# Turns of the gated recurrence in groups of four, and the last pair chunks moved between them (Trainium2, one core)

## Chip, cores and metric

The kernel runs on one core of a Trainium2 chip, in fp32. The metric is the device time of one execution in microseconds, lower is better.

## What is computed

Two RWKV-6 layers over x (2 sequences, 512 tokens, 512 channels, 32 heads of 16). Each layer mixes a token with its predecessor, projects, runs a recurrence over the tokens, normalises by head, gates, projects, and ends with a feed-forward part. Cut to what matters:

```
xxx = tanh((xa + sx * maa_x) @ maa_w1)        # 5 groups of 32
xw, xk, xv, xr, xg = xa + sx * (maa_j + xxx_j @ maa_w2_j)
w = exp(-exp(time_decay + tanh(xw @ td_w1) @ td_w2))
r, k, v, g = xr @ Wr.T, xk @ Wk.T, xv @ Wv.T, silu(xg @ Wg.T)
a = k_t (outer) v_t                           # per head, 16 x 16
out_t = r_t @ (u * a + s);  s = a + w_t * s
x = x + (groupnorm(out) * g) @ Wo.T           # then the feed-forward part
```

## The kernel before

**Tiles.** Eight tiles one after the other, four of 128 tokens for each layer, both sequences at once; channels lie on the partitions. C = 8 is 4 channel groups times 2 sequences, and an operand such as RB or KB is 128 x 1024. The stages of neighbouring tiles are interleaved: while tile n goes through its recurrence, the mixes, keys and values of tile n+1 are made. The last tile has no successor, so these parts are missing there (`nxt` false).

**The recurrence** is a scan over levels. At level i blocks of 2^i tokens are joined in pairs: the right block's r and the left block's k are scaled by decays (`scale_level` on VectorE, DVE), the other halves are copied by ScalarE (`copy_halves`). Levels 0 to 3 (blocks up to 8 tokens) are done by pair products in 17 chunks: GpSimd (POOL) makes r*k for all pairs (`products`), TensorE (PE) sums over a head with the block matrix HEAD into bank EX[c % 2] (`sum_pairs`), DVE multiplies with v and reduces (`use_pairs`, two instructions a chunk, L885 and L894). Chunks 9 to 16 are level 3. After the last one POOL adds the part to OE (the join, L286).

Levels 4, 5 and 6 (blocks of 16, 32, 64 tokens) and 7 (the state that is carried) go by matmuls, in 16 turns (TURNS, in the order of levels 4, 7, 5, 6). A turn (i, q, h) is block q of level i for half h of the 8 channel blocks. Each turn: PE multiplies keys and values of the block over its token rows into a PSUM bank (L595, `kv_pair`), DVE masks the bank to its heads and writes ST (L949; four ST buffers), and PE applies ST to r, accumulating in PO (L614, `apply_pair`). Turns of level 7 have no apply; DVE updates STATE instead (L956, L958). Turns go in pairs: the two blocks use different row groups of the array and the two banks EX[0] and EX[1]. Between them PE transposes the keys of the next level (L558), which ScalarE copies (`take_kt`), and does work of tile n+1: mixes V, R, G (L534; scaled by DVE at L840, with XA added by POOL at L242), the hidden part of the decay (L542) and three of four key column groups (L485). Which of these follows which turn stands in tables:

```
MIX_AFTER_TURN = {1: F_V, 5: F_R, 9: F_G}
DECAY_AFTER_TURN = 3
KEY_AFTER_TURN = {10: 0, 11: 1, 13: 2}
KT_AFTER_TURN = {1: 1, 5: 2, 9: 3}
```

**Order around it.** Every engine has its own program, written out by hand, and works it in order; semaphores count events. DVE, ahead of the recurrence: mix W, uses 9 and 10, mix K, use 11, level 4, uses 12 and 13, level 5, use 14, level 6, uses 15 and 16. PE: the sums 9 to 16, mixes W and K and the first key transposes between them, the carry (L642, r against STATE, after level 6), the turns, the OE matmuls (L674, which wait for the join), then the last key group, the decay (L553) and the V projection. DVE takes the finished sums from PO for the group norm (L970). POOL: products 12 to 16 with the adds of W and K, then in this order the join, the adds of mixes V, R, G, and the first 12 products of tile n+1. There are five product buffers; XM supplies two of them.

```
pe.wait_ge(s["mixed"], (m + 1) * NF)      # decay: all five adds of POOL
```

The mixes write the two banks of PM; the turns' products write EX; PT holds transposes and keys; PO the recurrence's output.

Of the kernel before, what the change touches and what calls it, by code (L numbers as in the profile page):

```python
# [27 lines left out]
F_W, F_K, F_V, F_R, F_G = range(NF)  # L28
# [6 lines left out]
def build(nc, x_in, vec_in, maa1_in, maa2_in, dec1_in, dec2_in, sq_in, st_in, const_in, out):  # L35
# [6 lines left out]
    with ctx:  # L42
# [6 lines left out]
        def sem(name):  # L49
            return ctx.enter_context(nc.semaphore(name))  # L50
# [46 lines left out]
        NST = 4  # L97
# [7 lines left out]

        WOFF = [2 * U - (2 * U >> i) for i in range(LEVELS + 1)]
# [33 lines left out]
        NPAIR = NTURN // 2  # L140
        APPLIED = [sum(u[0] != LEVELS for u in TURNS[t % 2:t + 1:2]) for t in range(NTURN)]
        NAPPLY = APPLIED[-1]
# [3 lines left out]
        MIX_AFTER_PRODUCT = [12, 15]  # L146
        MIX_AFTER_SUM = [10, 12]
        MIX_AFTER_USE = [9, 11]

        MIX_AFTER_TURN = {1: F_V, 5: F_R, 9: F_G}  # L150
        DECAY_AFTER_TURN = 3
        KEY_AFTER_TURN = {10: 0, 11: 1, 13: 2}
        NEXT_K_AT = 13
        SCALE4_AT = 12
        EARLY = CH_END[2]
        KT_AFTER_TURN = {1: 1, 5: 2, 9: 3}
# [6 lines left out]
        def kt_rows(j, c):  # L163
            return KTS[j % 2][:, c * P:(c + 1) * P]

        def half_rows(t, h):
# [9 lines left out]
            vt_ready vt_copied kt_ready kt_copied kv_ready_0 kv_ready_1 kv_masked carry_used applied_0 applied_1 state_done  # L176
# [4 lines left out]
        w_loaded = {k: sem("loaded_" + k) for k in SQW}  # L181
        block = ctx.enter_context(nc.Block())
# [121 lines left out]
        def _(act):  # L304
# [81 lines left out]
            def take_kt(n, j):  # L386

                scale = LMASK if ORDER[j] == 4 else 1.0
                if j > 1:

                    act.wait_ge(s["kv_ready_0"], n * NPAIR + FIRST_TURN[j - 1] // 2)
                    act.wait_ge(s["kv_ready_1"], n * NPAIR + FIRST_TURN[j - 1] // 2)
                for h in range(2):
                    act.wait_ge(s["kt_ready"], n * 2 * len(ORDER) + 2 * j + h + 1)
                    nc.scalar.activation(KTS[j % 2][:, h * BANK:(h + 1) * BANK], PT[:, h * BANK:(h + 1) * BANK], ACT.Copy, scale=scale).then_inc(s["kt_copied"], 1)

            def tile(n, l, tau, ln, lp, opens, t0p):
# [80 lines left out]
        def _(pe):  # L478
# [88 lines left out]
            def sum_pairs(n, lo, hi):  # L567
                for c in range(lo, hi):
                    i = CHUNKS[c][0]
                    pe.wait_ge(s["product_ready"], n * NCH + c + 1)  # L570
                    if c >= 2:

                        pe.wait_ge(s["pairs_used"], n * NCH + c - 1)
                    if i < 0:
                        for j in range(2):
                            last = nc.tensor.matmul(EX[c % 2][:, j * BT:(j + 1) * BT], HEADU[:, 2 * c + j, :],
                                                    PR[BUFFER[c]][:, j * BT:(j + 1) * BT], start=True, stop=True)
                    else:
                        last = nc.tensor.matmul(EX[c % 2][:, :], HEAD, PR[BUFFER[c]][:, :], start=True, stop=True)  # L579
                    last.then_inc(s["pairs_summed"], 1)  # L580

            def kv_pair(n, t):

                rows = []
                for d in range(2):
                    i, q, h = TURNS[t + d]
                    rows.append((0, P) if i == LEVELS else (2 * (1 << i) * q, max(1 << i, DM)))
                    if t >= 2:

                        pe.wait_ge(s["kv_masked"], n * NTURN + t + d - 1)  # L590
                for j in range(C // 2):
                    for d, (lo, wide) in enumerate(rows):
                        i, q, h = TURNS[t + d]
                        c = h * (C // 2) + j
                        last = nc.tensor.matmul(EX[(NCH + t + d) % 2][:, j * P:(j + 1) * P], kt_rows(ORDER.index(i), c)[lo:lo + wide, :],  # L595
                                                VT[lo:lo + wide, c, :], start=True, stop=True)
                        if j == C // 2 - 1:
                            last.then_inc(s["kv_ready_1" if d else "kv_ready_0"], 1)

            def apply_pair(n, t):  # L600

                if TURNS[t][0] == LEVELS:
                    return
                if t == 0:
                    pe.wait_ge(s["left_cleared"], n + 1)
                pe.wait_ge(s["kv_masked"], n * NTURN + t + 2)
                for j in range(C // 2):
                    for d in range(2):
                        i, q, h = TURNS[t + d]
# [4 lines left out]
                        last = nc.tensor.matmul(PO[lo:lo + wide, c * P:(c + 1) * P], RB[i % 4][:, c * T + lo:c * T + lo + wide],  # L614
                                                ST[(t + d) % NST][:, j, :], start=False, stop=False, skip_group_check=True)
                        if j == C // 2 - 1:
                            last.then_inc(s["applied_1" if d else "applied_0"], 1)

            def tile(n, l, tau, ln, lp, opens, t0p):
# [9 lines left out]
                sum_pairs(n, at, NEXT_K_AT)  # L629
# [6 lines left out]
                sum_pairs(n, NEXT_K_AT, NCH)  # L636
# [8 lines left out]
                for t in range(NTURN):  # L645
                    if t < 2:

                        pe.wait_ge(s["pairs_used"], (n + 1) * NCH - 1 + t)
                    j = ORDER.index(TURNS[t][0])
                    if t - FIRST_TURN[j] < 2:  # L650
                        pe.wait_ge(s["kt_copied"], n * 2 * len(ORDER) + 2 * j + t - FIRST_TURN[j] + 1)
                    if t % 2:
                        kv_pair(n, t - 1)
                    if t in KT_AFTER_TURN:

                        jn = KT_AFTER_TURN[t]
                        for h in range(2):
                            pe.wait_ge(s["kt_copied"], n * 2 * len(ORDER) + 2 * jn)
                            transposes(KB[ORDER[jn] % 3], h, s["kt_ready"])
                    if t >= 3 and t % 2:  # L660
                        apply_pair(n, t - 3)
                    if nxt and t in MIX_AFTER_TURN:
                        mix(m, MIX_AFTER_TURN[t])
                    if nxt and t == DECAY_AFTER_TURN:
                        decay_hidden(m)
                    if nxt and t in KEY_AFTER_TURN:
                        pe.wait_ge(s["kt_copied"], (n + 1) * 2 * len(ORDER))
                        project(m, ln, F_K, "Wk", PT, "k_ready", (KEY_AFTER_TURN[t],))
                apply_pair(n, NTURN - 2)


# [5 lines left out]
                if nxt:  # L677
                    project(m, ln, F_K, "Wk", PT, "k_ready", range(len(KEY_AFTER_TURN), G))
# [84 lines left out]
        def _(dve):  # L763
# [158 lines left out]
            def tile(n, l, tau, ln, lp, opens, t0p):  # L922
# [11 lines left out]
                use_pairs(n, at, SCALE4_AT)  # L934
                scale_level(n, 4)
                use_pairs(n, SCALE4_AT, NCH - 3)
                scale_level(n, 5)
                use_pairs(n, NCH - 3, NCH - 2)
                scale_level(n, 6)
                use_pairs(n, NCH - 2, NCH)  # L940
# [3 lines left out]
                for t, (i, q, h) in enumerate(TURNS):  # L944
                    dve.wait_ge(s["kv_ready_1" if t % 2 else "kv_ready_0"], n * NPAIR + t // 2 + 1)
                    if t >= NST:

                        dve.wait_ge(s["applied_1" if t % 2 else "applied_0"], n * NAPPLY + APPLIED[t - NST])
                    nc.vector.tensor_tensor(ST[t % NST][:, :, :], EX[(NCH + t) % 2][:, :].rearrange("p (c j) -> p c j", c=C // 2), hmask, ALU.mult).then_inc(s["kv_masked"], 1)  # L949
# [192 lines left out]
```

## Time and profile before

| | us |
|---|---|
| median of 3 runs | 1156.2 (1156.09 to 1157.65) |
| the profiled execution, its own time | 1160.73 |
| its span, first to last instruction | 1158.9 |
| PE busy | 1025.8 (89%) |
| DVE busy | 688.2 (59%) |
| ScalarE busy | 306.8 (26%) |
| POOL busy | 297.5 (26%) |

The span is that of one execution taken by the hardware profiler; the rest of its time lies around the span. Busy times say how full an engine is over the whole span, and not which engine sets the end in a stretch. PEclk is the granted clock of PE as a share of 2.4 GHz. "Idle before" in a timeline is the engine's idle time ahead of that row, with what ended it. A row of PE with x16 holds 16 matmul instructions, two for each fp32 matmul of the program.

### The profile page before, as it was taken

What the parts mean: (1) busy time and instruction counts of PE and PEld (TensorE: products, weight loads), DVE (VectorE), ACT (ScalarE), POOL (GpSimd) and SP (SyncE); (2) the same over time, 40 slices, a digit from 0 to 9 for tenths busy, and PEclk for the clock granted to TensorE, in tenths of its full rate; (3) what the DMA queues carried; (4) which work ended last, traced back from release to release, by engine and by line L of the source; (5) the groups of instructions that cost most, each with busy time, mean ns of one, the idle gap of its engine ahead of it and who ended that gap; (6) DMA issues with size and microseconds to landing.
All of it is one profiled execution on the core that took longest, in us unless ns stands there. A gap on an engine that the chain in (4) does not pass through costs nothing.

```text
span 1158.9 us, 13936 instructions
## 1 busy us (share of the span) xinstructions
PE 1025.8 (89%) x5232; PEld 712.0 (61%) x5232; DVE 688.2 (59%) x1135; ACT 306.8 (26%) x470; POOL 297.5 (26%) x196
## 2 busy tenths in 40 slices
PE   4977899998999799998999899998999989997747
PEld 2763586646775387745776377754877458764624
DVE  3248644856557863868458744667538685478440
ACT  1132104421233114322134212422143310541111
POOL 0334210542014420433114410234204241143000
PEclk9788699988999899998999879996999989999868
DMA  9100000000000003100012100000000000000000
GB/s 362 42 0 1 1 1 1 1 0 0 0 0 0 1 1 105 73 1 1 1 37 73 36 1 1 1 1 18 0 0 0 18 1 1 1 1 19 1 1 18
DMA packets 4768, 23.74 MB, mean 20 GB/s; under 512 B 560, under 2 KB 1200, under 8 KB 2544
## 3 DMA queue, kind: packets, MB, share of 16 engines
q1 hardware_dynamic: 4720, 23.08, 5.4%
q8 instruction: 32, 0.52, 0.2%
q14 instruction: 16, 0.13, 0.0%
HBM read 20.98 MB, written 2.10 MB: 20 GB/s over the span
## 4 chain that ended last, share of the span: by engine, by line
PE 59%; DVE 26%; issue 12%; ACT 2%; DVEq 0%; DMA 0%; POOLq 0%; POOL 0%; SPq 0%
PE PT L485 10%; PE PO L494 8%; PE EX L595 6%; PE PM L534 5%; PE EX L579 5%; PE PM L494 4%; PE PO L614 4%; DVE KB L867 3%; PE PM L485 3%; DVE QB L885 3%; PE PT L558 3%; DVE RD L894 2%; DVE MX L818 2%; DVE MX L840 2%; DVE RB L865 2%
## 5 line engine op out<-in xcount | busy, mean ns | idle before, releaser
L949 DVE TENSOR_TENSOR ST<-EX,CONST 128x512 f32<-128x512 f32 x128 | 83.0, 685 | 102.2 <-PE EX L595 101.9
L242 POOL TENSOR_TENSOR MX<-MX,XA 128x1024 f32<-128x1024 f32 x40 | 86.9, 2174 | 206.7 <-DVE MX L840 206.7
L270 POOL TENSOR_TENSOR PR<-RB,KB 128x512 f32<-128x512 f32 x80 | 110.2, 1391 | 113.7 <-DVE WT L869 63.0
L579 PE MATMUL EX<-PR,CONST 128*128 128x512 f32 x160 | 94.7, 688 | 39.0 <-DVE QB L885 25.8
L885 DVE TENSOR_TENSOR QB<-EX,VB 128x512 f32<-128x512 f32 x112 | 76.9, 687 | 63.4 <-PE EX L579 61.0
L264 POOL TENSOR_TENSOR PR<-RB,KB 128x512 f32<-128x512 f32 x16 | 23.3, 1474 | 306.2 <-ACT RB L354 306.2
L840 DVE SCALAR_TENSOR_TENSOR MX<-PM,VEC,SX 128x256 f32<-128x256 f32 x160 | 68.2, 478 | 48.9 <-PE PM L534 46.4
L579 PEld LDWEIGHTS EX<-PR,CONST 128*128 128x128 f32 x160 | 29.7, 211 | 77.9 <-issue 44.2
L534 PE MATMUL PM<-TH,MAA 32*128 32x256 f32 x256 | 73.3, 431 | 1.6 <-ACT THB L329 0.7
L894 DVE TENSOR_REDUCE RD<-QB 128x64 f32<-128x512 f32 (+2 forms) x104 | 71.3, 686 | 3.6
L614 PE MATMUL PO<-ST,RB 128*32 128x128 f32 (+1 forms) x896 | 69.8, 284 | 1.1 <-DVE ST L949 1.1
L579 PE MATMUL EX<-XM,CONST 128*128 128x512 f32 x80 | 53.9, 762 | 18.8 <-DVE QB L885 18.7
L865 DVE TENSOR_TENSOR RB<-RB,WT 128x512 f32<-128x512 f32 x56 | 52.7, 941 | 29.8 <-ACT RB L354 24.2
L485 PE MATMUL PT<-MX,Wv 128*128 128x256 f32 x256 | 62.4, 406 | 8.4 <-ACT KB L337 8.4
L595 PE MATMUL EX<-VT,SQ 32*128 32x128 f32 x768 | 65.3, 298 | 4.0 <-DVE ST L949 3.2
L534 PEld LDWEIGHTS PM<-TH,MAA 32*128 32x128 f32 x256 | 50.4, 207 | 25.3 <-issue 16.0
L485 PE MATMUL PO<-MX,Wfk 128*128 128x256 f32 x256 | 60.8, 394 | 4.2 <-DVE MX L818 4.2
L485 PE MATMUL PT<-MX,Wk 128*128 128x256 f32 x256 | 64.1, 396 | 0.0
L595 PEld LDWEIGHTS EX<-VT,SQ 32*128 32x128 f32 x768 | 54.8, 200 | 14.1 <-issue 9.5
L485 PEld LDWEIGHTS PT<-MX,Wv 128*128 128x128 f32 x256 | 51.5, 204 | 19.3 <-issue 6.9
L494 PE MATMUL PO<-Wo,XM 128*128 128x512 f32 x128 | 59.1, 616 | 3.3 <-DVE XM L985 3.3
L614 PEld LDWEIGHTS PO<-ST,RB 128*32 128x32 f32 (+1 forms) x896 | 53.9, 117 | 10.7 <-DVE ST L949 4.8
(116 smaller groups left out, 1723.7 us busy)
## 6 DMA issues: line engine op xcount, KB each, us to landing
Wk<-squares SPq DMA_DIRECT2D x2, 1024.0 KB, 7.6
Wv<-squares SPq DMA_DIRECT2D x2, 1024.0 KB, 7.4
Wr<-squares SPq DMA_DIRECT2D x2, 1024.0 KB, 8.5
Wg<-squares SPq DMA_DIRECT2D x2, 1024.0 KB, 9.5
Wo<-squares SPq DMA_DIRECT2D x2, 1024.0 KB, 11.8
Wfk<-squares SPq DMA_DIRECT2D x2, 1024.0 KB, 12.5
Wfr<-squares SPq DMA_DIRECT2D x2, 1024.0 KB, 13.3
Wfv<-squares SPq DMA_DIRECT2D x2, 1024.0 KB, 14.2
```

What stands on the lines that cost most here:

```text
L242: nc.gpsimd.tensor_tensor(mx[:, :, :, :], mx[:, :, :, :], XA[:, :, :, 1:T + 1], ALU.add).then_inc(s["mixed"], 1)
L270: nc.gpsimd.tensor_tensor(o[:, :].rearrange("p (k t s) -> p k t s", t=h, s=h), r.unsqueeze(3).broadcast_to(shape), k.unsqueeze(2).broadcas ...
L485: last = nc.tensor.matmul(out_ps[:, go * BT:(go + 1) * BT], w[:, gi, go * P:(go + 1) * P], rhs[:, gi * BT:(gi + 1) * BT], start=(gi == 0), ...
L494: last = nc.tensor.matmul(out_ps[:, b * E:(b + 1) * E], lhs[:, g * BT + b * T:g * BT + (b + 1) * T], w[:, g, :], start=(g == 0), stop=(g = ...
L534: last = nc.tensor.matmul(PM[:, g * BT:(g + 1) * BT], w2[:, g * P:(g + 1) * P], th, start=True, stop=True)
L579: last = nc.tensor.matmul(EX[c % 2][:, :], HEAD, PR[BUFFER[c]][:, :], start=True, stop=True)
L595: last = nc.tensor.matmul(EX[(NCH + t + d) % 2][:, j * P:(j + 1) * P], kt_rows(ORDER.index(i), c)[lo:lo + wide, :], VT[lo:lo + wide, c, :] ...
L614: last = nc.tensor.matmul(PO[lo:lo + wide, c * P:(c + 1) * P], RB[i % 4][:, c * T + lo:c * T + lo + wide], ST[(t + d) % NST][:, j, :], sta ...
L840: last = nc.vector.scalar_tensor_tensor(out=mx[:, g, :, :], in0=PM[:, g * BT:(g + 1) * BT].rearrange("p (b t) -> p b t", b=B), scalar=VEC[ ...
L885: nc.vector.tensor_tensor(out[:, :].rearrange("p (k t s) -> p k t s", t=h, s=h), EX[c % 2][:, :].rearrange("p (k t s) -> p k t s", t=h, s= ...
L894: chain(nc.vector.tensor_reduce(out=part[:, k0:k0 + nb, :], in_=QB[:, :].rearrange("p (k t s) -> p k t s", t=h, s=h), axis=AX.X, op=ALU.add))
L949: nc.vector.tensor_tensor(ST[t % NST][:, :, :], EX[(NCH + t) % 2][:, :].rearrange("p (c j) -> p c j", c=C // 2), hmask, ALU.mult).then_inc ...
```

## The change

Level 4 has four blocks. Its turns now go four at a time: four row groups of the array, and four banks, EX[0], EX[1] and the two banks of PM. As these turns hold PM, mixes V, R and G come behind them. Chunks 12 to 16 are no longer summed and used ahead of the level scalings and the carry, but between turns. POOL's adds of mixes W and K come after products 14 and 17 instead of 12 and 15; the rest of POOL's program is as it was. PE's order of the recurrence is written out instead of driven by tables. The core of the diff:

```diff
+        KV_BANKS = [EX[0][:, :], EX[1][:, :], PM[:, 0:BANK], PM[:, BANK:2 * BANK]]
-            for q in range(0, blocks, 2):
-                TURNS += [(i, q + d, h) for h in range(2) for d in range(min(2, blocks))]
+            step = min(blocks, 4)
+            TURNS += [(i, q, h) for h in range(2) for q in range(step)]
+        GROUP = [t % 4 if t < QUADS else t % 2 for t in range(NTURN)]
...
-        MIX_AFTER_PRODUCT = [12, 15]
+        MIX_AFTER_PRODUCT = [14, 17]
         MIX_AFTER_SUM = [10, 12]
-        MIX_AFTER_USE = [9, 11]
+        MIX_AFTER_USE = [9, 12]
+        MIX_AFTER_MASK = {9: F_V, 11: F_R, 13: F_G}
+        LATE = 12
+        LATE_AFTER_MASK = {9: (12, 14), 13: (14, 16), 15: (16, 17)}
...
 sum_pairs:
-                    if c >= 2:
+                    if masked is not None:
+                        pe.wait_ge(s["kv_masked"], n * NTURN + masked + c % 2 + 1)
+                    elif c >= 2:
                         pe.wait_ge(s["pairs_used"], n * NCH + c - 1)
...
 PE, after the carry:
+                pe.wait_ge(s["pairs_used"], n * NCH + LATE)
+                    pe.wait_ge(s["mix_scaled"], m * 2 * NF + 2 * F_K + 2)
+                state_products(n, (0, 1, 2, 3))
+                turn_k(n, 1)
+                apply(n, (0, 1, 2, 3))
+                pe.wait_ge(s["kv_masked"], n * NTURN + 4)
+                state_products(n, (4, 5, 6, 7))
+                pe.wait_ge(s["kv_masked"], n * NTURN + 6)
+                state_products(n, (8, 9))
+                turn_k(n, 2)
+                apply(n, (4, 5, 6, 7))
+                    mix(m, F_V)
+                sum_pairs(n, 12, 14, masked=8)
+                    decay_hidden(m)
+                pe.wait_ge(s["pairs_used"], n * NCH + 14)
+                state_products(n, (10, 11))
+                turn_k(n, 3)
+                    mix(m, F_R)
+                pe.wait_ge(s["kv_masked"], n * NTURN + 12)
+                state_products(n, (12, 13))
+                apply(n, (10, 11))
+                    key_columns(m, ln, (0,))
+                sum_pairs(n, 14, 16, masked=12)
+                    mix(m, F_G)
+                apply(n, (12, 13))
+                pe.wait_ge(s["pairs_used"], n * NCH + 16)
+                state_products(n, (14, 15))
+                    key_columns(m, ln, (1,))
+                sum_pairs(n, 16, 17, masked=14)
+                apply(n, (14, 15))
+                    key_columns(m, ln, (2,))
...
 DVE, ahead of the masks (uses 9 to 11 stand before):
+                for i in range(PAIR_LEVELS, LEVELS):
+                    scale_level(n, i)
...
 DVE, mask of turn t:
+                    dve.wait_ge(kv_ready[GROUP[t]], n * KV_TILE[GROUP[t]] + KV_COUNT[t])
+                    if t >= NST and TURNS[t - NST][0] != LEVELS:
+                        dve.wait_ge(applied[GROUP[t - NST]], n * APPLY_TILE[GROUP[t - NST]] + APPLY_COUNT[t - NST])
+                    nc.vector.tensor_tensor(ST[t % NST][:, :, :], KV_BANKS[GROUP[t]].rearrange("p (c j) -> p c j", c=C // 2), hmask, ALU.mult).then_inc(s["kv_masked"], 1)
+                    if nxt and t in MIX_AFTER_MASK:
+                        scale_mix(m, ln, MIX_AFTER_MASK[t])
+                    if t in LATE_AFTER_MASK:
+                        use_pairs(n, *LATE_AFTER_MASK[t])
```

On ScalarE, `take_kt(n, 2)` now stands ahead of the tanh of the decay's hidden part, and `take_kt` waits for the products of the level before in each of the four groups.

## Rows read from the trace of the kernel before

**Rows 1.** The page: its first line, busy times by engine, chain by engine.
```profile
span 1158.9 us, 13936 instructions
...
PE 1025.8 (89%) x5232; PEld 712.0 (61%) x5232; DVE 688.2 (59%) x1135; ACT 306.8 (26%) x470; POOL 297.5 (26%) x196
...
PE 59%; DVE 26%; issue 12%; ACT 2%; DVEq 0%; DMA 0%; POOLq 0%; POOL 0%; SPq 0%
```

**Rows 2.** Windows (us, busy us and instructions by engine, PEclk, DMA): two recurrences, two half-clock stretches.
```profile
134.40:170.20 35.80, 35.39 (x288) 28.16 (x288) 17.94 (x32) 3.75 (x7) 6.52 (x3) 0.86 0.00 1
...
538.00:569.00 31.00, 30.55 (x288) 24.89 (x288) 17.89 (x32) 3.63 (x7) 7.12 (x4) 1.00 0.01 2
...
263.90:274.20 10.30, 8.63 (x28) 5.33 (x30) 7.62 (x14) 1.15 (x2) 1.25 (x1) 0.50 0.00 0
...
526.70:533.60 6.90, 4.85 (x6) 1.63 (x6) 6.69 (x11) 2.82 (x5) 0.82 (x1) 0.51 0.00 0
```

**Rows 3.** The page's costliest group: line, engine, names, shapes, count, busy, mean, idle before.
```profile
L949 DVE TENSOR_TENSOR ST<-EX,CONST 128x512 f32<-128x512 f32 x128 | 83.0, 685 | 102.2 <-PE EX L595 101.9
```

**Rows 4.** Timeline of DVE ahead of the fourth recurrence: start, length, instructions, idle before.
```profile
520.15 1.66 DVE L840 SCALAR_TENSOR_TENSOR MX<-PM,VEC,SX 128x256 f32<-128x256 f32 x4 [0.27 <-PE PM L534]
521.73 0.68 DVE L885 TENSOR_TENSOR QB<-EX,VB 128x512 f32<-128x512 f32 x1
...
523.16 1.97 DVE L865 TENSOR_TENSOR RB<-RB,WT 128x512 f32<-128x512 f32 x1
525.05 1.55 DVE L867 TENSOR_TENSOR KB<-KB,WT 128x512 f32<-128x512 f32 x1
526.52 1.05 DVE L869 TENSOR_TENSOR WT<-WT 128x32 f32<-128x32 f32 x1
...
534.32 0.16 DVE L869 TENSOR_TENSOR WT<-WT 128x8 f32<-128x8 f32 x1
```

**Rows 5.** Timeline of PE around the same recurrence.
```profile
521.77 1.04 PE L558 MATMUL PT<-CONST,KB 128*128 128x128 f32 x8
...
528.32 3.75 PE L579 MATMUL EX<-PR,CONST 128*128 128x512 f32 x4 [4.65 <-DVE QB L885]
...
534.58 2.02 PE L642 MATMUL PO<-STATE,RB 128*128 128x128 f32 x16 [0.45 <-issue]
536.78 1.16 PE L595 MATMUL EX<-VT,SQ 32*128 32x128 f32 x16 [0.18 <-issue]
...
549.75 1.07 PE L614 MATMUL PO<-ST,RB 128*32 128x128 f32 x16
551.18 2.02 PE L595 MATMUL EX<-VT,KT 128*128 128x128 f32 x16 [0.37 <-DVE ST L949]
...
556.92 1.99 PE L485 MATMUL PT<-MX,Wk 128*128 128x256 f32 x8
...
569.08 1.96 PE L614 MATMUL PO<-ST,RB 128*64 128x128 f32 x16 [0.16 <-DVE ST L949]
570.97 2.05 PE L674 MATMUL PO<-CONST,OE 128*128 128x128 f32 x16
...
577.83 8.86 PE L485 MATMUL PT<-MX,Wv 128*128 128x256 f32 x32 [1.16 <-ACT KB L337]
```

**Rows 6.** Timeline of POOL in that tile.
```profile
522.41 2.17 POOL L242 TENSOR_TENSOR MX<-MX,XA 128x1024 f32<-128x1024 f32 x1
...
537.32 1.27 POOL L286 TENSOR_TENSOR OE<-OE,RD 128x512 f32<-128x512 f32 x1 [9.80 <-DVE RD L891]
```

**Rows 7.** Timeline of PE: mix and products at once.
```profile
540.08 0.37 PE L534 MATMUL PM<-TH,MAA 32*128 32x256 f32 x1
540.08 0.39 PE L595 MATMUL EX<-VT,SQ 32*128 32x128 f32 x4
```

**Rows 8.** Timeline of DVE: a mask and its state update.
```profile
553.02 0.69 DVE L949 TENSOR_TENSOR ST<-EX,CONST 128x512 f32<-128x512 f32 x1 [1.98 <-PE EX L595]
...
554.34 0.69 DVE L958 TENSOR_TENSOR STATE<-STATE,ST 128x512 f32<-128x512 f32 x1
```

More of the change, by code:

```diff
@@ L136, in build @@
             blocks = 1 if i == LEVELS else T // (2 << i)
-            for q in range(0, blocks, 2):
-                TURNS += [(i, q + d, h) for h in range(2) for d in range(min(2, blocks))]
+            step = min(blocks, 4)
+            TURNS += [(i, q, h) for h in range(2) for q in range(step)]
         NTURN = len(TURNS)
-        NPAIR = NTURN // 2
-        APPLIED = [sum(u[0] != LEVELS for u in TURNS[t % 2:t + 1:2]) for t in range(NTURN)]
-        NAPPLY = APPLIED[-1]
+        QUADS = 2 * (T // (2 << PAIR_LEVELS))
+        GROUP = [t % 4 if t < QUADS else t % 2 for t in range(NTURN)]
+        KV_COUNT = [GROUP[:t + 1].count(GROUP[t]) for t in range(NTURN)]
+        KV_TILE = [GROUP.count(r) for r in range(4)]
+        APPLY_GROUP = [GROUP[t] if TURNS[t][0] != LEVELS else None for t in range(NTURN)]
+        APPLY_COUNT = [APPLY_GROUP[:t + 1].count(GROUP[t]) for t in range(NTURN)]
+        APPLY_TILE = [APPLY_GROUP.count(r) for r in range(4)]
         FIRST_TURN = [[u[0] for u in TURNS].index(i) for i in ORDER]
         AHEAD = 12
-        MIX_AFTER_PRODUCT = [12, 15]
+        MIX_AFTER_PRODUCT = [14, 17]
         MIX_AFTER_SUM = [10, 12]
-        MIX_AFTER_USE = [9, 11]
[L150 to L154, printed above, removed]
+        MIX_AFTER_USE = [9, 12]
+        MIX_AFTER_MASK = {9: F_V, 11: F_R, 13: F_G}
+        LATE = 12
+        LATE_AFTER_MASK = {9: (12, 14), 13: (14, 16), 15: (16, 17)}
+        NKEY = 3
         EARLY = CH_END[2]
-        KT_AFTER_TURN = {1: 1, 5: 2, 9: 3}
         PR += [flat(XM)[:, h * BANK:(h + 1) * BANK] for h in range(2)]
@@ L181, in build @@
         w_loaded = {k: sem("loaded_" + k) for k in SQW}
+        kv_ready = [s[f"kv_ready_{r}"] for r in range(4)]
+        applied = [s[f"applied_{r}"] for r in range(4)]
         block = ctx.enter_context(nc.Block())
@@ L389, in take_kt @@
                 if j > 1:
-                    act.wait_ge(s["kv_ready_0"], n * NPAIR + FIRST_TURN[j - 1] // 2)
-                    act.wait_ge(s["kv_ready_1"], n * NPAIR + FIRST_TURN[j - 1] // 2)
+                    for r in range(4):
+                        before = GROUP[:FIRST_TURN[j - 1]].count(r)
+                        if before:
+                            act.wait_ge(kv_ready[r], n * KV_TILE[r] + before)
                 for h in range(2):
@@ L405, in tile @@
                 take_kt(n, 1)
+                take_kt(n, 2)
                 if nxt:
                     decay_hidden_tanh(m)
-                for j in range(2, len(ORDER)):
-                    take_kt(n, j)
+                take_kt(n, 3)
                 act.wait_ge(s["gcentred"], n + 1)
@@ L580, in sum_pairs, with state_products, apply @@
                     last.then_inc(s["pairs_summed"], 1)
[L582 to L590, printed above, removed]
+            def state_products(n, turns):
                 for j in range(C // 2):
-                    for d, (lo, wide) in enumerate(rows):
-                        i, q, h = TURNS[t + d]
+                    for t in turns:
+                        i, q, h = TURNS[t]
+                        lo, wide = (0, P) if i == LEVELS else (2 * (1 << i) * q, max(1 << i, DM))
                         c = h * (C // 2) + j
-                        last = nc.tensor.matmul(EX[(NCH + t + d) % 2][:, j * P:(j + 1) * P], kt_rows(ORDER.index(i), c)[lo:lo + wide, :],
+                        last = nc.tensor.matmul(KV_BANKS[GROUP[t]][:, j * P:(j + 1) * P], kt_rows(ORDER.index(i), c)[lo:lo + wide, :],
                                                 VT[lo:lo + wide, c, :], start=True, stop=True)
                         if j == C // 2 - 1:
[L598 to L606, printed above, removed]
+                            last.then_inc(kv_ready[GROUP[t]], 1)
+            def apply(n, turns):
+                pe.wait_ge(s["kv_masked"], n * NTURN + turns[-1] + 1)
                 for j in range(C // 2):
-                    for d in range(2):
-                        i, q, h = TURNS[t + d]
+                    for t in turns:
+                        i, q, h = TURNS[t]
                         c = h * (C // 2) + j
@@ L614, in apply_pair, with turn_k, key_columns @@
                         last = nc.tensor.matmul(PO[lo:lo + wide, c * P:(c + 1) * P], RB[i % 4][:, c * T + lo:c * T + lo + wide],
-                                                ST[(t + d) % NST][:, j, :], start=False, stop=False, skip_group_check=True)
+                                                ST[t % NST][:, j, :], start=False, stop=False, skip_group_check=True)
                         if j == C // 2 - 1:
-                            last.then_inc(s["applied_1" if d else "applied_0"], 1)
+                            last.then_inc(applied[GROUP[t]], 1)
+            def turn_k(n, j):
+                for h in range(2):
+                    pe.wait_ge(s["kt_copied"], n * 2 * len(ORDER) + 2 * j)
+                    transposes(KB[ORDER[j] % 3], h, s["kt_ready"])
+            def key_columns(m, l, groups):
+                pe.wait_ge(s["kt_copied"], m * 2 * len(ORDER))
+                project(m, l, F_K, "Wk", PT, "k_ready", groups)
             def tile(n, l, tau, ln, lp, opens, t0p):
@@ L644, in tile @@
                 last.then_inc(s["carry_used"], 1)
[L645 to L668, printed above, removed]
@@ new lines, in tile @@
+                state_products(n, (4, 5, 6, 7))
+                pe.wait_ge(s["kv_masked"], n * NTURN + 6)
+                pe.wait_ge(s["kt_copied"], n * 2 * len(ORDER) + 4)
+                state_products(n, (8, 9))
+                turn_k(n, 2)
+                apply(n, (4, 5, 6, 7))
+                if nxt:
+                    pe.wait_ge(s["kv_masked"], n * NTURN + 8)
+                    mix(m, F_V)
+                sum_pairs(n, 12, 14, masked=8)
+                if nxt:
+                    decay_hidden(m)
@@ L672, in tile @@
+                if nxt:
+                    mix(m, F_G)
+                apply(n, (12, 13))
+                pe.wait_ge(s["pairs_used"], n * NCH + 16)
+                pe.wait_ge(s["kt_copied"], (n + 1) * 2 * len(ORDER))
+                state_products(n, (14, 15))
+                if nxt:
+                    key_columns(m, ln, (1,))
+                sum_pairs(n, 16, 17, masked=14)
+                apply(n, (14, 15))
+                if nxt:
+                    key_columns(m, ln, (2,))
                 pe.wait_ge(s["pairs_joined"], n + 1)
@@ L677, in tile @@
                 if nxt:
-                    project(m, ln, F_K, "Wk", PT, "k_ready", range(len(KEY_AFTER_TURN), G))
+                    project(m, ln, F_K, "Wk", PT, "k_ready", range(NKEY, G))
                     decay(m)
```

26 lines of the change are left out of this document (8 added, 18 removed).

## Prediction, made before the changed kernel was run

> **What bounds the kernel now.** The page first: TensorE (PE) is busy 1025.8 of 1158.9 us, and the chain that ended last runs 59% through PE and 26% through VectorE (DVE) [rows 1]. So one asks stretch by stretch which of the two ends last. A tile (there are eight) takes some 131 us at full clock. I follow the fourth, whose recurrence begins at 538.0 us. The windows over the recurrences come next [rows 2]: from 538.00 to 569.00 PE is busy 30.55 of 31.00 us and DVE only 17.89. The recurrence is a PE stretch; DVE's 102.2 us of idle time before its masks are waits for PE [rows 3], and cost nothing. Ahead of it the picture turns round. On DVE's timeline [rows 4] the last mix, the pair uses and the three level scalings follow without a gap up to 534.48; PE waits 4.65 us for a use at 528.32 and starts the carry at 534.58 [rows 5]. So the stretch before the carry is DVE's, the recurrence PE's, and the change moves work from the first into the second.
>
> **Before the carry.** Mix K (520.15) and use 11 (521.73 to 523.16, so 1.43 for a use's multiply and reduce) change places [rows 4], so level 4 starts where it did, near 523.0. The two uses between level 4 and 5, one between 5 and 6, and the two after 6 go away. Level 4 took 1.97 + 1.55 + 1.05 because POOL worked on the same SBUF tiles [rows 4, 6]. POOL made products 12 to 14 up to 522.41 [rows 6]; with 12 and 13 moved ahead of its add of mix W, where it was idle, it makes 14 to 16 in that time (buffers are free once sum 11 is done), so only its add of mix K (2.17) overlaps: level 4 ends at 525.8, level 5 at 527.1; level 6 needs ScalarE's clearing and two copies (1.6 after level 4), so it runs 527.45 to 528.8. The carry starts at 528.9 for 534.58: **5.6 us earlier**. PE then has nothing from 521.8 to 528.9. Mixes W and K, ScalarE's key copies and the first transposes are hidden under this DVE stretch, and so are POOL's adds of W and K moved behind products 14 and 17, as their users come after the recurrence starts.
>
> **Price of a quad.** A pair of 32-row state products takes 1.16 us, 1.09 to the next instruction [rows 5]. No four groups run together before, but at 540.08 four product matmuls and a mix matmul of a third row group are issued in 0.22 us, the pace of the products alone [rows 7]. Low end: four groups cost as much as two (1.09, apply 1.00). High end: as two pairs. I take the low end, nearest to rows 7; it saves 2 x (1.09 + 1.00) = 4.2 us of PE a tile, and the high end puts 4.2 back. By the Trainium skill (TensorE: Matmul & The Clock Gate, Measured speedup vs the span model) four row groups gain 3.07 times, not 4, an estimate of some 0.3 us more a quad or apply, so +1.1 a tile and +9 in all; the trace shows full pace for three groups only.
>
> **The recurrence, laid out from those prices** (carry 2.02 from 528.9; masks 0.60 each; transposes 1.02; mix 1.92; decay hidden as a mix; key column 1.92; sum 0.88; [rows 5, 8]):
> (a) Quad 1 at 531.15 to 532.25, transposes to 533.3. The apply needs all four masks: 532.35 + 4 x 0.60 = 534.8. PE idle 1.6.
> (b) Apply to 535.9, quad 2 to 537.05. Turns 8 and 9 write banks 0 and 1, so wait for masks 4 and 5: 538.5. Idle 1.5.
> (c) Turns 8, 9 (2.02), transposes, apply of quad 2: 542.5. Mask 8 writes the ST buffer of turn 4, so DVE is held until 542.55, with nothing else in its queue. Masks with state updates 2 x 2.06 [rows 8], mix V 1.66: 548.4. PE meanwhile does mix V and sums 12, 13, to 546.4, waits 1.3 for half of mix V, decay hidden (from 547.7) to 549.6.
> (d) Turns 10, 11 wait for use 13's multiply, queued on DVE behind mix V: 550.65, idle 1.05. Then PE is dense: products 1.09, transposes 1.02, mix R 1.92, products 1.09, apply 1.00, key 1.92, sums 1.8, mix G 1.92, apply 1.00: 563.3.
> (e) Turns 14, 15 wait for use 15, behind the scaling of mix G: 565.45. Idle 2.15.
> (f) Products 2.02, key 1.92, sum 16 0.9, apply 1.96, key 1.92: 574.2; the last use and POOL's join (1.27, [rows 6]) end at 573.3, hidden. The OE matmuls 2.0: wkv is complete at **576.2 for 573.0, +3.2**.
> Check by work: to the 37 us that PE does in this stretch now, the sums add 4.4 and the quads save 4.2; the idle time of 8 us is what is new, against well under 1.
> (g) POOL's program has the join in front of its adds of mixes V, R, G, and the join now waits for chunk 16. Before they ran inside the recurrence (the join at 537.32, [rows 6]). Now: 573.3 + 3 x 2.17 = 579.8. Queued on PE behind that wait are the decay and the V projection, which waited only for the key copy (577.83, [rows 5]). The decay takes as long as a mix, ends at 581.85, and V starts then: **+4.0 a tile**. Seven tiles have a successor: +28.
> (h) The last tile has no mixes, keys or decay; the same walk gives 34.5 us from its first product to wkv where 30.8 were, less the 5.6: -1.9.
>
> **The clock.** From 526.70 to 533.60 the granted clock is 0.51, half of 2.4 GHz, after 4.6 us without a matmul, and it is over before the carry; in the second and sixth tile it lasts from 263.90 to 274.20 [rows 2]. With 7.1 us of idle PE and the carry at 528.9, carry and quad 1 fall into it. Carry at half clock took 3.77 against 2.02. Third, fourth and seventh tile: +1.75, and about 1 for the quad, 2.8 each; second and sixth, where the carry is slow already, 1.5 each; first and fifth, half clock there already (35.80 for 31.00 us [rows 2]), 0, bounds -3 to +5. Sum +11; bounds of the whole: 0, if the clock returns before 529, and +24, if all five tiles behave as the first (5 x 4.8).
>
> **Sum.** 28 - 2 + 11 = +37 on the profiled execution's 1160.7; that one stands 4.5 above the median of 1156.2, so 1193 for the median. About 0.2%, 2.3 us, is what a measurement of this kernel can tell from no change.
>
> **Rivals.**
> 1. Faster: DVE's late uses are hidden in time in which DVE was idle anyway. For it: DVE has 13 us free in each recurrence [rows 2] and the moved work is 7.2. It decides at (a) to (e): PE's 8.0 us of idle a tile must fall below 4.0. With none of it and no clock loss: 7 x (4.0 - 8.0) - 2 = -30, 1126. Against: DVE's free time lies between turns, each of which waits for the other engine. Chance 0.14.
> 2. Quads run like two pairs (banks or row groups collide): 8 x up to 4.2, 1193 to 1227. Against: rows 7. Chance 0.12.
> 3. Half clock through every recurrence, as in the first tile: 1193 - 11 + 24 = 1206. Chance 0.15.
> 4. PE follows the new order but the moved uses replace equal waits: no change, 1156. The carry's 5.6 us and the added wait would have to cancel by accident. Chance 0.03.
> The masks: the Trainium skill (TensorEngine Tiling (Array Packing), PSUM Bottleneck) warns that tiling speeds TensorE up but not PSUM's evacuation, which may become the bound. It speaks against this change; the row has a mask at 0.60 us, so four take 2.4 against 1.09 of a quad. By the rule the gain of 4.2 is partly given back; steps (a) and (b), from rows alone, give back 3.1 of it.
> The forecast itself 0.56. Together: faster 0.14, same 0.03, slower 0.83. The range, 1156 to 1224, leaves out rival 1 and the far end of rival 2.
>
> **What would show it.** Right: carry 5 to 6 us nearer to mix K; the span from carry to the first group-norm reduce some 9 us longer; DVE's mask 8 idle on an apply (L614's successor); POOL's adds of V, R, G back to back after the join; the decay matmuls waiting for POOL; half clock on the carry. Wrong: PE busy over 95% in the recurrence (rival 1), quads over 1.5 us at full clock (rival 2), V starting straight after the key copy (step g).

## The result and the profile after

The changed kernel takes 1207.4 us median (1204.3 to 1211.6, 4 runs) against 1156.1 (1155.0 to 1157.7): ratio 1.045, 95% interval 1.041 to 1.049. It is slower, by 51 us where 37 were forecast. The profiled execution took 1211.6 us, with a span of 1209.8.

From the page one learns only that PE is busy for a smaller share (89% before, [rows 1]):

```profile
span 1209.8 us, 13819 instructions
...
PE 1007.8 (83%) x5232; PEld 703.9 (58%) x5232; DVE 683.2 (56%) x1135; ACT 307.1 (25%) x470; POOL 294.4 (24%) x196
```

The timeline of PE in the fourth tile shows the steps of the walk (start, length, instructions, idle time before; [rows 5] of before):

```profile
535.28 3.78 PE L542 MATMUL PM<-TH,MAA 32*128 32x256 f32 x8
538.99 1.97 PE L566 MATMUL PT<-CONST,KB 128*128 128x128 f32 x8
546.52 3.71 PE L651 MATMUL PO<-STATE,RB 128*128 128x128 f32 x16 [5.56 <-DVE WT L898]
...
551.26 1.10 PE L566 MATMUL PT<-CONST,KB 128*128 128x128 f32 x8
554.04 1.08 PE L615 MATMUL PO<-ST,RB 128*32 128x128 f32 x32 [1.69 <-DVE ST L973]
...
557.59 2.05 PE L600 MATMUL EX<-VT,KT 128*128 128x128 f32 x16 [1.36 <-DVE ST L973]
...
566.73 1.91 PE L550 MATMUL PM<-MX,DEC 128*64 128x256 f32 x8 [1.14 <-DVE MX L869]
569.47 1.16 PE L600 MATMUL EX<-VT,SQ 32*128 32x128 f32 x16 [0.82 <-DVE QB L914]
...
583.28 2.99 PE L600 MATMUL EX<-VT,KT 64*128 64x128 f32 x16 [2.01 <-DVE QB L914]
586.20 3.78 PE L493 MATMUL PT<-MX,Wk 128*128 128x256 f32 x8
589.77 1.64 PE L590 MATMUL EX<-XM,CONST 128*128 128x512 f32 x2
...
595.07 1.95 PE L703 MATMUL PO<-CONST,OE 128*128 128x128 f32 x16
...
600.63 3.21 PE L561 MATMUL PM<-THB,LOWB 64*128 64x256 f32 x8 [1.89 <-POOL MX L248]
```

Seven idle times stand in the brackets. Ahead of the carry 5.56 us; then 1.69 for the four masks, 1.36 for masks 4 and 5, 1.14 for mix V, 0.82 for use 13, 2.01 for use 15. The last five make 7.0 us, where the same five in the walk make 7.6. In the seven tiles with a successor they come to 7.0 to 7.9 us. The 1.89 us ahead of the decay is a wait for POOL's adds. The quad is quick: its four groups are issued together, 32 instructions from 550.15 to 551.33.

```profile
550.15 0.38 PE L600 MATMUL EX<-VT,SQ 32*128 32x128 f32 x2
550.17 0.38 PE L600 MATMUL PM<-VT,SQ 32*128 32x128 f32 x2
...
551.05 0.28 PE L600 MATMUL PM<-VT,SQ 32*128 32x128 f32 x2
```

DVE's timeline: mix K is late because PE makes it at half clock (535.28, 3.78 us for 1.99), level 4's KB row takes 2.66 us beside POOL's add of mix K, mask 8 waits for an apply, mix G for PE.

```profile
539.10 0.88 DVE L869 SCALAR_TENSOR_TENSOR MX<-PM,VEC,SX 128x256 f32<-128x256 f32 x2 [0.74 <-PE PM L542]
...
540.49 2.66 DVE L896 TENSOR_TENSOR KB<-KB,WT 128x512 f32<-128x512 f32 x1
...
561.61 0.69 DVE L973 TENSOR_TENSOR ST<-EX,CONST 128x512 f32<-128x512 f32 x1 [2.88 <-PE PO L615]
...
579.52 1.67 DVE L869 SCALAR_TENSOR_TENSOR MX<-PM,VEC,SX 128x256 f32<-128x256 f32 x4 [3.83 <-PE PM L542]
```

POOL, with the add of mix K, and with the join and the three other adds back to back:

```profile
540.06 2.54 POOL L248 TENSOR_TENSOR MX<-MX,XA 128x1024 f32<-128x1024 f32 x1 [2.17 <-DVE MX L869]
...
592.94 1.26 POOL L292 TENSOR_TENSOR OE<-OE,RD 128x512 f32<-128x512 f32 x1 [50.34 <-DVE RD L920]
594.16 6.42 POOL L248 TENSOR_TENSOR MX<-MX,XA 128x1024 f32<-128x1024 f32 x3
```

The windows show the half clock (columns as in [rows 2]; the granted clock is the sixth entry behind the length). The three stretches are the one ahead of the carry (533.0 to 546.5), the whole recurrence, and its end, right after the idle time of 2.01 us:

```profile
533.00:546.50 13.50, 7.65 (x18) 4.57 (x19) 11.38 (x19) 4.19 (x7) 7.43 (x5) 0.50 0.00 1
546.50:597.00 50.50, 43.46 (x363) 33.67 (x364) 24.46 (x42) 3.63 (x7) 4.06 (x3) 0.90 0.00 1
583.20:591.30 8.10, 8.02 (x26) 5.89 (x26) 2.00 (x4) 0.00 (x0) 0.00 (x0) 0.58 0.01 2
```

**The books.** Each profile was cut at three marks a tile: start of the carry, end of the OE matmuls (wkv complete), start of the V projection. Sums over all tiles, us:

```
                       before    after   difference   forecast
up to the carries       743.1    709.1      -34.0        -44.8
carry to wkv            319.9    397.1      +77.2        +76.7
wkv to V (seven)         34.0     42.0       +8.0         +5.6
last wkv to the end      61.9     61.6       -0.3          0
sum                    1158.9   1209.8      +50.9        +37.5
```

(Up to the carries: the first carry's start and the stretches from V to the next carry. Forecast: 8 x -5.6; 7 x 8.8 + 3.7 + the 11.4 us of clock; 7 x 0.8, the difference of its +4.0 and +3.2.) So 11 of the 13 us that the forecast missed lie ahead of the carries, 2 behind wkv. That the middle row fits to 0.5 us is luck. The first and fifth tile take 51.4 and 51.3 us where the forecast comes to 54.4, and the last takes 42.4 for 36.6; the other five are within 1 us of it. In the last tile the carry runs at half clock, PE waits 9.2 us behind it, and from the longest of these waits on it has half clock again (0.50 from 1126.9 to 1137.1):

```profile
1105.83 3.75 PE L651 MATMUL PO<-STATE,RB 128*128 128x128 f32 x16 [6.69 <-DVE WT L898]
...
1127.40 2.08 PE L600 MATMUL EX<-VT,SQ 32*128 32x128 f32 x16 [2.31 <-DVE QB L914]
```

### The profile page after: what moved, and what is told of

It reads as the page before. It is cut to its first block and busy times, and to the rows that moved or that the text cites. A ratio compares the mean times of both kernels' runs of the same rounds, so it can differ in the third digit from the quotient of the medians.

```text
span 1209.8 us, 13819 instructions
## 1 busy us (share of the span) xinstructions
PE 1007.8 (83%) x5232; PEld 703.9 (58%) x5232; DVE 683.2 (56%) x1135; ACT 307.1 (25%) x470; POOL 294.4 (24%) x196
## 5 line engine op out<-in xcount | busy, mean ns | idle before, releaser
L973 DVE TENSOR_TENSOR ST<-EX,CONST 128x512 f32<-128x512 f32 x96 | 62.5, 686 | 107.6 <-PE EX L600 84.2
L292 POOL TENSOR_TENSOR OE<-OE,RD 128x512 f32<-128x512 f32 x8 | 10.0, 1255 | 398.0 <-DVE RD L920 398.0
L590 PE MATMUL EX<-PR,CONST 128*128 128x512 f32 x160 | 85.8, 636 | 16.3 <-DVE RD L914 6.4
L493 PE MATMUL PT<-MX,Wk 128*128 128x256 f32 x256 | 75.9, 450 | 0.0
L651 PE MATMUL PO<-STATE,RB 128*128 128x128 f32 x128 | 29.6, 425 | 50.1 <-DVE WT L898 50.1
L493 PEld LDWEIGHTS PT<-MX,Wk 128*128 128x128 f32 x256 | 55.1, 225 | 13.1 <-issue 4.8
L600 PE MATMUL EX<-VT,KT 128*128 128x128 f32 (+1 forms) x256 | 40.6, 322 | 26.4 <-DVE QB L914 14.8
L894 DVE TENSOR_TENSOR RB<-RB,WT 128x512 f32<-128x512 f32 x56 | 45.6, 814 | 30.0 <-ACT RB L360 24.5
L615 PE MATMUL PO<-ST,RB 128*32 128x128 f32 (+1 forms) x896 | 51.0, 278 | 12.9 <-DVE ST L973 12.9
L896 DVE TENSOR_TENSOR KB<-KB,WT 128x512 f32<-128x512 f32 x56 | 61.7, 1102 | 0.0
L420 ACT ACTIVATE SQ<-XM 128x1024 f32<-128x1024 f32 x8 | 8.5, 1057 | 209.5 <-DVE XM L998 209.5
```

The lines of the kernel that those rows point to most:

```text
L493: last = nc.tensor.matmul(out_ps[:, go * BT:(go + 1) * BT], w[:, gi, go * P:(go + 1) * P], rhs[:, gi * BT:(gi + 1) * BT], start=(gi == 0), ...
L600: last = nc.tensor.matmul(KV_BANKS[GROUP[t]][:, j * P:(j + 1) * P], kt_rows(ORDER.index(i), c)[lo:lo + wide, :], VT[lo:lo + wide, c, :], s ...
L896: step(nc.vector.tensor_tensor(halves(KB[(i + 1) % 3][:, :], h)[0], halves(KB[i % 3][:, :], h)[0], wr.unsqueeze(2).broadcast_to([P, nk, h] ...
L973: nc.vector.tensor_tensor(ST[t % NST][:, :, :], KV_BANKS[GROUP[t]].rearrange("p (c j) -> p c j", c=C // 2), hmask, ALU.mult).then_inc(s["k ...
```

## Experiments

Ratios below are to the kernel before, on the same chip; its median was 1159.0 in the first four runs, 1156.5 in the next four and 1156.4 in the last three. For the changed kernel it was 1156.1. So differences between medians of these groups are good to 2 or 3 us only. Half-clock time is the sum of a profile's stretches at 1.2 GHz; it includes the first 2 us after the last instruction.

**Quads without late chunks** (`a_quads_only`).

```diff
-        LATE_AFTER_MASK = {9: (12, 14), 13: (14, 16), 15: (16, 17)}
+        LATE_AFTER_MASK = {}
...
+                sum_pairs(n, 13, NCH)
```

Sums, uses, level scalings and POOL's adds of W and K are back in the order of before; the mixes V, R and G stay behind the quads.

> The quads alone, with the mixes behind them; all 17 chunks are used ahead of the turns again. My theory: four masks in a row and the mixes behind the quads cost about what the quads save. Walked from the carry: idle 1.6 and 1.5 us at the masks and 3.2 us ahead of the decay's hidden part, 7 less than the 4.2 us saved leaves about 2.9 us a tile, so some 1176 us (1160 to 1190). Rival, the quads pay in full and only the late chunks cost: 8 x 4.2 less than before, 1122 us.

1187.4 us, ratio 1.024 (1.018 to 1.031). The change's own order of mixes and masks costs time even with the late chunks left where they were. The waits are where the walk had them, and the decay's hidden part runs at half clock behind its own wait:

```profile
549.11 1.08 PE L615 MATMUL PO<-ST,RB 128*32 128x128 f32 x32 [1.69 <-DVE ST L977]
...
561.80 3.65 PE L550 MATMUL PM<-MX,DEC 128*64 128x256 f32 x8 [3.29 <-DVE MX L868]
```

From carry to wkv the fourth tile takes 42.1 us for 38.4, 3.7 more where 2.9 were expected; 3.65 for 1.94 us in the second row is half clock. Over the whole profile half clock lasts 249 us for 187 before, and the median is 11 us above the 1176 expected, still within 1160 to 1190. The rival that quads pay in full falls in this order of the work.

**Late chunks without quads** (`a_late_only`).

```diff
-        GROUP = [t % 4 if t < QUADS else t % 2 for t in range(NTURN)]
+        GROUP = [t % 2 for t in range(NTURN)]
...
-                state_products(n, (0, 1, 2, 3))
+                state_products(n, (0, 1))
```

> The late chunks alone: turns in pairs again in two banks, mixes and chunks 12 to 16 at the same turns as in the changed kernel. My theory: the pairs take 4.2 us more of PE, but the waits for four masks go, and turns 8 and 9 end only 0.4 us later on VectorE, so within 5 us of the changed kernel, 1207 to 1213. Rival, the quads are what costs: 1180 or less. Rival, the quads pay in full beside the late chunks: 1207 + 8 x 4.2, 1240.

1228.1 us, ratio 1.063 (1.057 to 1.069): above my range of 1207 to 1213. By the profiles it is 12 us longer than the changed kernel (1221.7 for 1209.8), by the medians 20. I had one place wrong. With pairs, each waits for the masks of the last:

```profile
564.02 1.16 PE L600 MATMUL EX<-VT,SQ 32*128 32x128 f32 x16 [0.42 <-DVE ST L979]
...
566.55 1.16 PE L600 MATMUL EX<-VT,SQ 32*128 32x128 f32 x16 [0.38 <-DVE ST L979]
...
571.62 2.05 PE L600 MATMUL EX<-VT,KT 128*128 128x128 f32 x16 [0.38 <-DVE ST L979]
```

A pair takes 2.53 us from start to start, and turns 8 and 9 begin 10.8 us after the first product (560.84); with quads it is 7.4 (550.15 to 557.59). Mask 8, though, is not held by an apply here, so that DVE's chain is only 1.2 us later. From carry to wkv the fourth tile takes 51.7 us for 50.5. So quads gave 1.2 us of their 4.2 there. The 12 us of the profiles make 1.5 a tile, but almost half of them lie in the fifth tile, which ran 26 us at half clock for 11; the medians make 2.6, give or take 1. The half with the moved chunks costs more than the half with the quads (ratio 1.063 for 1.024). Both have the mixes behind level 4, so what that order costs by itself is not separated.

**Four mends of one wait each**, all on the changed kernel.

```diff
 POOL (b_pool_order): the join behind the adds
-                pool.wait_ge(s["part_ready"], n + 1)
...
                 add_mix(m, f)
+                pool.wait_ge(s["part_ready"], n + 1)
 PE (b_mixg_early)
                 apply(n, (10, 11))
                 if nxt:
+                    mix(m, F_G)
                     key_columns(m, ln, (0,))
                 sum_pairs(n, 14, 16, masked=12)
-                if nxt:
-                    mix(m, F_G)
 PE (b_early_quad)
+                state_products(n, (0, 1, 2, 3))
                 for c in range(C):
                     last = nc.tensor.matmul(PO[:, c * P:(c + 1) * P], RB[LEVELS % 4][:, c * T:(c + 1) * T], STATE[:, c, :],
...
-                state_products(n, (0, 1, 2, 3))
 DVE (b_free_st): turns 8 and 9
-                    nc.vector.tensor_tensor(ST[t % NST][:, :, :], KV_BANKS[GROUP[t]]...
+                    nc.vector.tensor_tensor(ST_OF(t), KV_BANKS[GROUP[t]]...
```

The waits that go with them move too: with the first quad those for its banks and keys, with the buffer those of the later masks.

> The changed kernel with POOL's adds of mixes V, R, G ahead of the join. If PE's decay waits for POOL as step (g) says, the wait of 1.9 us ahead of the decay goes and V follows the key copy: 7 x 1.8, about 1195, and a little less if half clock goes with it. If VectorE's and ScalarE's chain of the group norm sets that point anyway: 1207.

1200.5 us, ratio 1.036 (1.030 to 1.042). Decay and V follow at once, and from wkv to V it is 34.0 us in all, the figure of before, for 42.0. That is step (g), shown; 1.1 us a tile, not 1.8, since the expectation took the wait and the half-clock decay of this one tile for all.

```profile
599.35 1.99 PE L561 MATMUL PM<-THB,LOWB 64*128 64x256 f32 x8
602.50 7.17 PE L493 MATMUL PT<-MX,Wv 128*128 128x256 f32 x32 [1.16 <-ACT KB L343]
```

> The changed kernel with mix G ahead of the first key column and of sums 14 and 15. VectorE then scales it while PE works, and turns 14 and 15 wait under 0.5 us where they waited 2.0: at least 7 x 1.6, 1196. If that idle time is also what brings half clock at the end of the recurrence (products 2.99 us, key column 3.78, sum 1.64 where 2.05, 1.92, 0.9 are full speed), another 3.4 a tile goes: about 1175. Rival, VectorE's uses are late anyway: 1207.

1175.8 us, ratio 1.016 (1.010 to 1.022): the larger of the two gains expected, to 1175. The same products at the end of the recurrence wait 0.37 us for 2.01 and run at full clock, 2.05 us for 2.99:

```profile
571.25 2.05 PE L600 MATMUL EX<-VT,KT 64*128 64x128 f32 x16 [0.37 <-DVE QB L913]
573.22 1.99 PE L493 MATMUL PT<-MX,Wk 128*128 128x256 f32 x8
```

Carry to wkv goes from 397.1 to 364.7, some 4.7 us for each tile with a successor: 1.6 of idle time and some 3 of half clock. Of the four waits taken up here this is the largest loss, and two thirds of it is clock.

> The changed kernel with the first quad ahead of the carry instead of behind it. It runs while VectorE scales levels 4 to 6, so the masks 0 to 3 run beside the carry and the transposes, and both the quad (1.1 us) and the idle time of 1.7 us at the first apply leave the path: 8 x 2.8, about 1185, less if PE's shorter gap ahead of the carry keeps the clock up. If that gap were set by something else than the order (keys copied late, banks not free): 1207.

1186.7 us, ratio 1.024 (1.020 to 1.029), as expected (1185). The carry and the transposes run beside the masks, and the apply (546.63) has no idle time before it:

```profile
541.45 3.76 PE L656 MATMUL PO<-STATE,RB 128*128 128x128 f32 x16 [5.26 <-DVE WT L898]
545.00 1.71 PE L566 MATMUL PT<-CONST,KB 128*128 128x128 f32 x8
546.63 1.08 PE L615 MATMUL PO<-ST,RB 128*32 128x128 f32 x32
```

> The changed kernel with the masked products of turns 8 and 9 in a buffer of their own (the level 7 tile of r, free after the carry), so that they don't wait for the apply of turn 4. If that wait holds VectorE's chain, as step (c) says, masks 8 and 9, mix V, uses 12 and 13 and turns 10 and 11 come 2 us earlier: 8 x 2.0, about 1191. If PE's mix V and sums bound that stretch: 1207.

1203.0 us, ratio 1.039 (1.034 to 1.043): a gain of 4, where 16 were expected. Mask 8 no longer waits for the apply (its idle time is 0.72 for 2.88):

```profile
563.63 0.69 DVE L977 TENSOR_TENSOR RB<-EX,CONST 128x512 f32<-128x512 f32 x1 [0.72 <-PE EX L603]
```

Carry to wkv falls by 14.9 in all, 5.4 of it in the last tile. The fourth gains the 2.0 us of the walk, the seven with a successor 1.4 on average. Up to the carries it takes 713.6 for 709.1, and the half-clock time of the whole profile rises from 256 to 272 us. The wait went as expected, and more half clock goes with a smaller gain; why the clock fell more often was not settled.

**The clock by itself** (`b_fill_carry`).

```diff
+                        pe.wait_ge(s["tiles_done"], n + 1)
+                        for c in range(2):
+                            nc.tensor.matmul(PO[:, 0:2 * P], IDENT, CONST[:, 0:2 * P], start=True, stop=True)
...
+                for c in range(10):
+                    nc.tensor.matmul(PO[:, 0:2 * P], IDENT, CONST[:, 0:2 * P], start=True, stop=True)
```

> The changed kernel with idle matmuls added in PE's gaps ahead of the carry: 2 ahead of sum 11 and 10 behind the transposes, 0.48 us each at full clock, into the output bank before the carry overwrites it. Nothing else changes. If half clock there is what made the gain ahead of the carry 0.6 to 7 us too small and the carry 3.7 us long, the carry goes back to 2.0 and mix K to 1.9: 2 to 3 us a tile, 1185 to 1192. If the clock isn't the cause, or the added matmuls delay the carry at half clock (4.8 us more): 1207 to 1240.

1191.7 us, ratio 1.029 (1.025 to 1.033). Work that nothing needs makes the kernel 16 us faster. Up to the carries it takes 697.5 for 709.1: 45.6 less than before, where the prediction had 44.8 (5.6 a tile; the tiles range from 2.3 to 7.2). Half-clock time falls from 256 to 139 us. The carry is not yet at full speed in this tile (3.20 for 2.02), so part of the half clock stays:

```profile
533.55 4.48 PE L654 MATMUL PO<-CONST 128*128 128x256 f32 x20
541.38 3.20 PE L659 MATMUL PO<-STATE,RB 128*128 128x128 f32 x16 [3.35 <-DVE WT L906]
```

**All mends together, and two questions to it.** `c_all` has the four mends; `d_all_fill` adds the idle matmuls (2 and 8); `d_all_pairs` goes back to pairs with the mends kept; `d_before_fill` puts idle matmuls into the kernel before.

```diff
 d_before_fill, PE
+                sum_pairs(n, NEXT_K_AT, NEXT_K_AT + 1)
+                for c in range(8):
+                    nc.tensor.matmul(PO[:, 0:2 * P], IDENT, CONST[:, 0:2 * P], start=True, stop=True)
+                sum_pairs(n, NEXT_K_AT + 1, NCH - 1)
+                for c in range(2):
+                    nc.tensor.matmul(PO[:, 0:2 * P], IDENT, CONST[:, 0:2 * P], start=True, stop=True)
-                sum_pairs(n, NEXT_K_AT, NCH)
+                sum_pairs(n, NCH - 1, NCH)
```

> The changed kernel with four mends at once: POOL's adds ahead of the join, mix G earlier, the first quad ahead of the carry, turns 8 and 9 in a buffer of their own. If the waits named in the walk are the whole loss they add up: 1207 less 12, 30, 22 and 16, about 1127. If they overlap or the moved vector work itself is the loss, it stays above the kernel before, 1156.

1128.7 us, ratio 0.975 (0.971 to 0.979): faster than the kernel before. By themselves the mends gained 7, 32, 21 and 4 us, 64 in all; together 79. By the spans of the profiles it is 9, 35, 24 and 9 us, 77 in all, and 86 together. So the losses add up, and a little more; where the surplus comes from was not taken apart. Carry to wkv is 40.9 in the fourth tile, 2.5 above the 38.4 of before, while the carry still starts some 5 us sooner.

> The version with the four mends, with idle matmuls in PE's gaps ahead of the carry (2 ahead of sum 11, 8 between the first quad and the carry). There the quad and the carry still run at half clock: carry 3.75 for 2.02, transposes 1.57 for 1.04. If full clock comes back before the carry: 2 us a tile less, 1110 to 1116 for 1129. If the added matmuls run at half clock themselves and hold the carry up: 1129 to 1145.

1109.1 us, ratio 0.957 (0.953 to 0.962): a little better than expected. The carry is back at 2.02 us:

```profile
502.56 3.72 PE L662 MATMUL PO<-CONST 128*128 128x256 f32 x16
507.89 2.02 PE L667 MATMUL PO<-STATE,RB 128*128 128x128 f32 x16 [1.61 <-DVE WT L908]
509.75 1.04 PE L569 MATMUL PT<-CONST,KB 128*128 128x128 f32 x8
510.72 1.08 PE L618 MATMUL PO<-ST,RB 128*32 128x128 f32 x32
```

> The version with the four mends, but level 4 in pairs and two banks, the first pair ahead of the carry. It shows what quads are worth once the waits behind them are mended. In the changed kernel they were worth 1.5 us a tile of the 4.2 that they save on PE (12 us by the profiles), as the turns wait for masks in either form. If that holds: 1129 plus 12, about 1141. If quads pay in full where PE is dense: 8 x 4.2, about 1162.

1156.5 us (10 runs), ratio 0.999 (0.997 to 1.001): 28 us above the version with quads, between the two numbers expected (12 and 33 above) and nearer to the second. In the fourth tile carry to wkv is 44.5 for 40.9, so quads now give 3.6 of their 4.2 us, where they gave 1.2. Over all tiles the profiles have 31 us from carry to wkv for 12. The medians say it less clearly, 3.5 us a tile for 2.6, which their spread does not part. So what quads are worth seems to hang on the waits around them.

> The kernel before, with 8 idle matmuls in PE's gap behind sum 13 and 2 ahead of sum 16, so that the clock's part is seen without the change. Half clock there costs 6.5 us in the first and fifth tile (recurrence 35.8 for 31.0, carry 3.8 for 2.0) and 1.8 in the second and sixth: 1140 if all of it comes back. If the clock falls all the same, or the added matmuls hold the sums up: 1156 to 1165.

1146.3 us, ratio 0.990 (0.985 to 0.994): 10 us, where 16 were hoped for. The first recurrence runs at full clock, 38.3 us from carry to wkv for 45.6, but the stretches ahead of the carries grow by 6.8 us in all. The added matmuls do not hold the sums up: behind them DVE is as little idle as before. In the fourth tile the half clock now falls on mix K, and DVE waits for it there:

```profile
515.29 0.88 DVE L847 SCALAR_TENSOR_TENSOR MX<-PM,VEC,SX 128x256 f32<-128x256 f32 x2 [2.10 <-PE PM L534]
```

So 1.0% was had by idle matmuls alone; the best version, with the mends and idle matmuls, has 4.3%, and the mends without them 2.5%.

## Why the prediction came out as it did

- **The carry 5.6 us earlier.** The order of work was right, the size not: 34.0 us gained for 44.8. The step took mix K and level 4 at full clock. In the first and last tile hardly anything was left (+1.3 and -1.2 in those two stretches). With idle matmuls the gain is 45.6, so in the sum the missing 11 us are clock. One smaller part: level 4 took 3.4 us where the step had 2.8. Its KB row took 2.66 us beside POOL's add, and that add works on MX and XA. So the slowing does not need POOL to work on the same tiles, as the prediction has it; it goes with POOL working at the same time.
- **Price of a quad.** Right: 32 instructions in 1.18 us at full clock, for 16 in 1.16 of a pair. By the figure of the Trainium skill (TensorE: Matmul & The Clock Gate, Measured speedup vs the span model) a quad was estimated at 0.3 us more; this trace has 0.02 for these short fp32 matmuls, and the measurement decides. What the price is set against was not quite right. At 538.89 mix V and a pair, 3.0 us of work, take 2.07 together [rows 5], so the kernel before paid less than 1.09 for two of its four pairs. The changed kernel gains the same way at mix R and turns 12 and 13 (571.58 to 573.65), where the walk adds both up.
- **Steps (a) to (e).** The waits were found one by one: 1.6, 1.5, 1.3, 1.05, 2.15 forecast, 1.69, 1.36, 1.14, 0.82, 2.01 measured. The experiments on mix G and the first quad took away the waits of (e) and (a), and the one on the ST buffer DVE's wait in (c), each with about the effect on its place in the fourth tile that the walk gives. Two sums in the prediction do not close: the waits add up to 7.6 and not 8.0, and the check by work (37 + 4.4 - 4.2 + 8) gives 45.2 where the walk has 47.3. Of the 2 us between them, 0.7 is PE's busy time, which was 37.7 and not 37, and about 1.1 the overlap of mixes and pairs before the change, which the walk leaves out.
- **Step (g).** Right in kind, and from wkv to V 1.1 us a tile for 0.8: half clock on the decay in some tiles.
- **The clock.** This is the term that was mis-sized. I put 11 us on carry and first quad and nothing elsewhere. In the fourth tile half clock cost 1.4 us there (2.8 forecast), as it was over when the quad began, and 3 us at the end of the recurrence, behind the idle time of step (e), where the forecast had none. In the first and fifth tile the forecast kept all the half clock of the recurrences before, and it fell from 16 to 11 us. The last tile was given no clock term; its carry ran at half clock and so did some 10 us behind use 13. These errors cancel in the middle row of the books. What was left out altogether is the half clock ahead of the carries. One reading was loose as well: before the change the granted clock falls at 526.70, inside the 4.65 us without a matmul and not after them.
- **The signs.** The carry is 5.4 us nearer to mix K (9.0 us behind it for 14.4), the adds are back to back, the decay waits for POOL. The span from carry to the first group-norm reduce grew by 12 us and not by 9, the clock being the rest.
- **Rivals.** Rival 1 (late uses hidden) needed under 4.0 us of idle PE a tile; it was 7.0. Rival 2 fell by the quad's price. Rival 3, half clock all through, did not come in this form: the granted clock is 0.90 over the recurrence, with half clock at its two ends. But its time, 1206, is the nearest to the 1207.4 measured, and its 4.8 us of clock a tile are close to the 4.4 of the fourth. So the clock cost about what rival 3 has, in other places. Rival 4, no change, fell: the time moved by 51 us. The sign of the forecast and its chain of waits held; of the 51 us it had 37.

Not tried: the late chunks with no quads and the ST buffer mended alone, the mixes V, R and G moved alone, and a version that keeps mix V out of DVE's chain of step (c).

## What to carry over

Before work is moved into a stretch that looks half empty on one engine, lay both programs side by side, and ask at each wait what is queued in front of the releaser: here DVE had 13 us free a recurrence, and 7 us of uses still cost more than they gave, until the order was changed in three places and one buffer was added. When an engine is made faster in one place (quads), move up what can fill the wait behind it at the same time; in the fourth tile quads gave 1.2 us in one order and 3.6 in the other. Count each new idle time of PE twice, once for itself and once for the half clock that may follow it, and look there with a cheap filler before giving a change up.

## What the runs showed of the hardware

Four 32-row groups, each with its own bank, keep the pace that each has in a pair: 32 fp32 matmul instructions in 1.18 us for 16 in 1.16. Idle time of 2.01 us after a dense stretch was followed by 7 us at 1.2 GHz (granted clock 0.58 from 583.2 to 591.3), while 1.69 and 1.36 us a few microseconds apart were not. It was so in all seven tiles with a successor (2.01 to 2.10 us of idle time; in the third the half clock lasted 3.4 us). Twelve fp32 matmuls a tile that nobody reads (20 instructions in 4.48 us, 4 more ahead of them) took 117 us of half clock out of the profile and 16 us off the time. A VectorE row that took 0.69 us alone took 2.66 (from 540.49) beside an add of GpSimd on other tiles (from 540.06, 2.54 us).
